# Eight-core fused polynomial-attention and quantised FFN block: GpSimd emptied, weights in rings of their own, int16 rounding, products transposed by DMA

**Profile.** How to read it: one execution, slowest core, us unless ns; L and a number is a source line. 1 busy time by engine, 2 the same in 40 slices (tenths; PEclk the granted TensorE clock), 3 DMA queues, 4 the chain that set the end, 5 groups by cost and what they waited for, 6 DMA issues and landing times.

```text
span 162.6 us, 1500 instructions; the slowest of 8 cores (156.9 to 162.6 us)
## 1 busy us (share of the span) xinstructions
PE 93.5 (58%) x498; PEld 54.0 (33%) x501; DVE 92.0 (57%) x156; ACT 62.4 (38%) x111; POOL 62.0 (38%) x64
## 2 busy tenths in 40 slices
PE   7689979800422766491000496399973688123693
PEld 2148868600211555370000142135431243010442
DVE  0579799400307999710020999527750718999712
ACT  3476698940111371431000666038790100713300
POOL 0142448000109999410002999402231029990000
PEclk9978999975555799969655579659999569965569
DMA  4899999998000000099600000087940000000003
GB/s 78 230 352 322 333 345 325 283 329 295 35 0 4 0 2 0 3 311 269 255 0 0 0 4 0 0 229 232 314 160 0 0 0 0 0 4 0 0 0 129
DMA packets 7511, 19.69 MB, mean 121 GB/s; under 512 B 912, under 2 KB 1552, under 8 KB 7504
## 3 DMA queue, kind: packets, MB, share of 16 engines
q1 hardware_dynamic: 7072, 19.53, 37.7%
q10 hardware_dynamic: 432, 0.07, 0.3%
HBM read 19.08 MB, written 0.52 MB: 121 GB/s over the span
## 4 chain that ended last, share of the span: by engine, by line
issue 38%; DVE 25%; POOL 14%; PE 9%; DMA 7%; ACT 4%; SPq 1%; POOLq 0%; DVEq 0%; ACTq 0%
DVE w_up_split L601 7%; DVE w_down_split L607 5%; DMA w_up_split<-in_w_s 5%; POOL w_down_split L429 4%; PE bank L829 4%; POOL w_down_split L407 3%; DVE w_bit L636 3%; POOL h_split L418 3%; DMA w_down_split<-in_w_poly 3%; PE bank L768 2%; DVE w_bit L634 2%; PE bank L754 2%; POOL w_bit_down_raw L429 2%; DVE term L658 1%; ACT w_up_split L470 1%
## 5 line engine op out<-in xcount | busy, mean ns | idle before, releaser
L754 PE MATMUL bank<-xT_split,w_up_split 128*128 128x256 f16 (+1 forms) x240 | 32.4, 298 | 24.3 <-DVE w_up_split L601 21.9
L754 PEld LDWEIGHTS bank<-xT_split,w_up_split 128*128 128x128 f16 (+1 forms) x240 | 25.8, 111 | 30.3 <-DVE w_up_split L601 12.5
L607 DVE SCALAR_TENSOR_TENSOR w_down_split<-w_down_split 128x512 f16<-128x512 f32 (+1 forms) x17 | 23.5, 1426 | 10.0 <-POOL w_down_split L407 9.9
L793 PE MATMUL bank<-w_down_split,h_split 128*128 128x512 f16 (+1 forms) x60 | 17.8, 451 | 11.5 <-DVE w_down_split L607 11.5
L601 DVE SCALAR_TENSOR_TENSOR w_up_split<-w_up_split 128x512 f16<-128x512 f32 (+1 forms) x22 | 18.8, 885 | 7.3 <-POOL w_up_split L399 6.8
L793 PE MATMUL bank<-w_down_split,term_split 128*128 128x512 f16 x42 | 11.5, 434 | 18.2 <-DVE w_down_split L607 18.1
L429 POOL TENSOR_SCALAR w_down_split<-w_down_split,r_w_mean 128x1376 f32<-128x1376 f32 x8 | 16.5, 2076 | 0.0
L407 POOL TENSOR_SCALAR w_down_split<-w_down_split 128x512 f16<-128x512 f32 (+1 forms) x10 | 6.9, 701 | 23.9 <-DMA w_down_split<-in_w_down 12.5
L619 DVE TENSOR_REDUCE w_abs_whole<-w_abs_total 128x1 f32<-128x4 f32 (+1 forms) x3 | 0.5, 157 | 25.9 <-POOL w_abs_total L424 25.9
L809 PE MATMUL bank<-w_bit,xqT 128*128 128x512 bf16 (+1 forms) x46 | 12.2, 422 | 4.8 <-DVE w_bit L636 3.9
L470 ACT ACTIVATE w_up_split<-w_up_split 128x512 f16<-128x512 f32 x13 | 7.9, 626 | 17.4 <-DVE w_up_split L601 13.8
(11 more groups left out here) (86 smaller groups left out, 139.0 us busy)
## 6 DMA issues: line engine op xcount, KB each, us to landing
w_up_split<-in_w_f SPq DMA_DIRECT2D x9, 512.0 KB, 16.4
w_down_split<-in_w_bg SPq DMA_DIRECT2D x4, 688.0 KB, 13.9
w_down_split<-in_w_bu SPq DMA_DIRECT2D x4, 688.0 KB, 21.1
w_down_split<-in_w_down SPq DMA_DIRECT2D x3, 768.0 KB, 11.8
w_down_split<-in_w_poly SPq DMA_DIRECT2D x3, 512.0 KB, 7.5
w_bit_down_raw<-in_w_bd SPq DMA_DIRECT2D x2, 768.0 KB, 10.6
w_bit_down_raw<-in_w_bd SPq DMA_DIRECT2D x2, 512.0 KB, 9.1
xin<-in_x SPq DMA_DIRECT2D x2, 256.0 KB, 5.0
```

The costliest lines, as they stand in the source:

```text
L607: nc.vector.scalar_tensor_tensor(slot(WD, u, 1)[0:rows, :], raw_words(WD, u)[0:rows, :], WS, slot(WD, u, 0)[0:rows, :], ALU.mult, ALU.subt ...
L754: ins = nc.tensor.matmul(to, slot(WF, u, wp, n * k, n), xT[:, xp, k, :], start=(k == 0 and wp == xp), stop=(k == KC - 1 and wp == 1))
L793: ins = nc.tensor.matmul(acc[t][:, :], a, slot(WD, u, wp)[0:rows, :], start=(u == 0 and ap == wp), stop=(u == ND - 1 and ap == 1))
```

**Starting point.**

| | before |
|---|---|
| time, median of 3 runs (range) | 165.36 us (165.09 to 167.51) |
| span of the profiled execution, slowest core (all cores) | 162.6 us (156.9 to 162.6) |
| busy: TensorE / VectorE / ScalarE / GpSimd | 93.5 / 92.0 / 62.4 / 62.0 us |
| chain that ended last, by engine | issue 38%, VectorE 25%, GpSimd 14%, TensorE 9%, DMA 7%, ScalarE 4% |
| loaded and stored by a core | 19.69 MB, mean 121 GB/s |
| mean granted TensorE clock, die 0 / die 1 | 0.790 / 0.720 |

**Reference program.**

```python
xn = layernorm(x)                                   # x: 2 x 1024 x 512
# branch 1: H=512, S=128, F=1248, G=6
approx_up = xn @ up_w.T
delta = xn @ gate_w.T - local_point
out = approx_up @ local_approx_output.T
for m in 1..6:                                      # terms of a polynomial in delta; m > 4 only where |delta| <= 2.5
    out += (delta**m / m! * approx_up) @ fuse_weight[:, :, m-1].T
out += (silu(xn @ ffn_gate_w.T) * (xn @ ffn_up_w.T)) @ ffn_down_w.T
# branch 2: I=1376, each weight matrix as sign-like values
w_q = clip(round(w / (mean(abs(w)) + eps)), -1, 1)  # mean over the whole matrix
xq = int4_quant(xn)                                 # clip(round(...), -8, 7), per token
inter = int8_quant(up * square(relu(gate)))         # clip(round(x * 127 / max|x|), -128, 127), per token
out2 = inter @ w_down_q.T
result = x + out + out2
```

**Change tried.** Raw and split weights get a ring or a place for each class: a ring of four raw and three split pairs for the up side, the same for the down side, and places for the raw gate/down and up matrices of branch 2. Loads are in one interleaved order, held back by the low split four groups earlier. Both units of a pair, or up to two down units, are split by one instruction each (ScalarE high, VectorE low). Rounding goes by conversion to int16 in place of the large constant, on VectorE and for four pieces on ScalarE. GpSimd keeps the two rstd powers, one copy, and the three all-reduces. The int8 products are transposed by DMA from SBUF to SBUF, not by TensorE with copies on ScalarE. Warm-up matmuls differ. The order of each engine's steps is new.

```diff
+S_AT = 1
+RAW_F, SPLIT_F = 4, 3
+RAW_D, SPLIT_D = 4, 3
+DG = [(0, 1), (1, 2), (3, 2), (5, 2), (7, 2), (9, 2), (11, 2), (13, 2), (15, 1), (16, 1)]
+HB = [(0, 1), (1, 2), (3, 2), (5, 2), (7, 2), (9, 1)]
+TB = [(0, 1), (1, 2), (3, 2), (5, 2)]
+DOWN_CHUNKS = [(0, 3), (3, 6), (6, 8), (8, 10), (10, 11)]
+ROUND_ACT = [(1, 0), (1, 1), (2, 0), (2, 1)]
+Q8T_PARTS = [(0, 6), (6, 11)]
+OUT_PARTS = [(0, 0, 512), (1, 0, 256), (1, 256, 512)]
...
 POOL_ORDER = [
-    ("rstd", 0), ("rstd", 1), ("ident_bf16",), ("w_hi", 2), ("w_hi", 3), ("w_hi", 5), ("w_hi", 7), ("term_lo", 0),
-    ("h_lo", 0), ("term_lo", 1), ("w_hi", 11), ("term_lo", 2), ("term_lo", 3), ("term_lo", 4), ("bit_total", GATE),
-    ("w_hi", 14), ("rounded", GATE, 0), ("rounded", GATE, 1), ("rounded", GATE, 2), ("w_hi", 19),
-    ("rounded", GATE, 3), ("w_hi", 20), ("w_hi", 21), ("subtracted", GATE, 3), ("term_lo", 5), ("h_lo", 1),
-    ("h_lo", 2), ("h_lo", 3), ("h_lo", 4), ("dw_hi", 0), ("bit_total", UP), ("h_lo", 5), ("dw_hi", 1),
-    ("rounded", UP, 0), ("rounded", UP, 1), ("rounded", UP, 2), ("rounded", UP, 3), ("term_lo", 6), ("h_lo", 6),
-    ("h_lo", 7), ("h_lo", 8), ("h_lo", 9), ("dw_hi", 7), ("dw_hi", 9), ("dw_hi", 10), ("dw_hi", 11), ("dw_hi", 12),
-    ("bit_total", DOWN), ("dw_hi", 13), ("dw_hi", 14), ("rounded", DOWN, 0), ("dw_hi", 16), ("rounded", DOWN, 1),
-    ("rounded", DOWN, 2), ("rounded", DOWN, 3), ("rounded", DOWN, 4), ("subtracted", DOWN, 0),
-    ("subtracted", DOWN, 2), ("subtracted", DOWN, 3),
+    ('rstd', 0), ('idb',), ('rstd', 1), ('bit_total', 0), ('bit_total', 1), ('bit_total', 2),
...
-        SHIFT = 4
-        WF = sb("w_up_split", [P, NU + SHIFT, 1024], F16)
-        WD = sb("w_down_split", [P, ND + SHIFT + 1, 1024], F16)
-        WB = sb("w_bit", [P, 2, KC * I], BF16)
-        WBD = sb("w_bit_down", [P, NI, H], BF16)
-        RAW = sb("w_bit_down_raw", [P, NI * H], F32)
-
-
-        region = WF[:, :, :].rearrange("p u c -> p (u c)").bitcast(F32)
...
+        RING_WORDS = (RAW_F + SPLIT_F) * 1024
+        LATE_WORDS = TT * I + TT * NI * P // 2 + TT * H + 2 * 512
+        region = sb("up_rings", [P, max(RING_WORDS, LATE_WORDS)], F32)
+        raw_f = region[:, 0:RAW_F * 1024].rearrange("p (s c) -> p s c", s=RAW_F)
+        split_f = region[:, RAW_F * 1024:RING_WORDS].bitcast(F16).rearrange("p (s h c) -> p s h c", s=SPLIT_F, h=2)
...
+        raw_d = sb("w_down_raw", [P, RAW_D, 2 * H], F32)
+        split_d = sb("w_down_split", [P, SPLIT_D, 2, 2 * H], F16)
+        raw_gd = sb("w_bit_raw_gate_down", [P, max(KC * I, NI * H)], F32)
+        raw_u = sb("w_bit_raw_up", [P, KC * I], F32)
+        WB = sb("w_bit", [P, 2, KC * I], BF16)
+        WBD = sb("w_bit_down", [P, NI * H], BF16)
...
+            def load_w(p):
+                j = FP[p]
+                if p >= RAW_F:
+                    sp.wait_ge(w_lo, p - RAW_F + 1)
+                if j == "s":
+                    src = w_s
+                elif j < NF - 1:
+                    src = w_f[:, 1024 * j:1024 * (j + 1)]
                 else:
-                    sp.dma_start(WF[:, first:first + 2, :].bitcast(F32)[:, :, 0:U_COLS[-1]],
-                                 w_f_tail.rearrange("p (u c) -> p u c", u=2)).then_inc(got_wf[j], 16)
+                    src = w_f_tail
...
+                    if k == 0:
+                        for i in range(KC):
+                            rounded(sp, GATE, i)
...
-            def load_d(n):
-                o, count = D_LOADS[n]
-                if n == 0:
-                    clipped(sp, GATE)
-                if n == FIRST_OVER_UP:
-                    clipped(sp, UP)
+            def load_d(g):
+                o, c = DG[g]
+                if g >= RAW_D:
+                    sp.wait_ge(d_lo, g - RAW_D + 1)
...
+                sp.wait_ge(q8_ready, t + 1)
+                for n, (c0, c1) in enumerate(Q8T_PARTS):
+                    sp.dma_start_transpose(q8T[:, t, c0:c1, :], q8[:, t, P * c0:P * c1]).then_inc(q8T_ready[t][n], 16)
...
-            def dw_hi(u):
-                rows = D_ROWS[u]
-                d_unit_got(pool, u)
-                if u >= SHIFT:
-                    pool.wait_ge(d_lo, u - SHIFT + 1)
-                nc.gpsimd.tensor_scalar(slot(WD, u, 0)[0:rows, :], raw_words(WD, u)[0:rows, :], WS, 0.0, ALU.mult,
-                                        ALU.add).then_inc(d_hi_pool, 1)
-
-            def term_lo(m):
-                pool.wait_ge(t_hi_ready, m + 1)
-                nc.gpsimd.tensor_tensor(t_s[:, 1, m, :], t32[:, m, :], t_s[:, 0, m, :],
-                                        ALU.subtract).then_inc(t_lo_ready, 1)
-
-            def h_lo(j):
...
-            def rounded(m, k):
-                raw, _, rows = BITS[m][k]
-                pool.wait_ge(bit_mean, BIT_MEANS * (m + 1))
-                nc.gpsimd.tensor_scalar(raw, raw, rw[0:rows, m:m + 1], MAGIC, ALU.mult, ALU.add).then_inc(bit_round, 1)
...
-            def subtracted(m, k):
-
-                raw, dst, _ = BITS[m][k]
-                pool.wait_ge(bit_round, BASE[m] + k + 1)
-                nc.gpsimd.tensor_scalar(dst, raw, -MAGIC, 1.0, ALU.add, ALU.mult).then_inc(bit_sub_pool, 1)
...
+            def high_w(p):
+                act.wait_ge(got_w[p], 16)
+                if p >= SPLIT_F:
+                    act.wait_ge(up_ready, p - SPLIT_F + 1)
+                nc.scalar.mul(split_pair(p, 0), raw_pair(p), WS).then_inc(w_hi, 1)
+
+            def high_d(g):
+                act.wait_ge(got_d[g], 16)
+                if g >= SPLIT_D:
+                    act.wait_ge(down_done, sum(DG[g - SPLIT_D]))
+                nc.scalar.mul(split_group(g, 0), raw_group(g), WS).then_inc(d_hi, 1)
...
+            def rounds(m, k):
+                raw, dst, rows = piece(m, k)
+                act.wait_ge(bit_mean, BIT_MEANS * (m + 1))
+                nc.scalar.activation(dst.bitcast(I16), raw, ACT.Copy, scale=rw[0:rows, m:m + 1]).then_inc(bit_round_act, 1)
...
+            def low_w(p):
+                dve.wait_ge(w_hi, p + 1)
+                nc.vector.scalar_tensor_tensor(split_pair(p, 1), raw_pair(p), WS, split_pair(p, 0), ALU.mult,
+                                               ALU.subtract).then_inc(w_lo, 1)
+
+            def low_d(g):
+                dve.wait_ge(d_hi, g + 1)
+                nc.vector.scalar_tensor_tensor(split_group(g, 1), raw_group(g), WS, split_group(g, 0), ALU.mult,
+                                               ALU.subtract).then_inc(d_lo, 1)
...
+            def rounds(m, k):
+                raw, dst, rows = piece(m, k)
+                dve.wait_ge(bit_mean, BIT_MEANS * (m + 1))
+                nc.vector.tensor_scalar(dst.bitcast(I16), raw, rw[0:rows, m:m + 1], 1.0, ALU.mult,
+                                        ALU.min).then_inc(bit_round_dve, 1)
+
+            def clip(m, k):
+                _, dst, _ = piece(m, k)
+                rounded(dve, m, k)
+                nc.vector.tensor_scalar(dst, dst.bitcast(I16), 1.0, -1.0, ALU.min, ALU.max).then_inc(bit_clip, 1)
...
+            def t_lo(b):
+                o, c = TB[b]
+                dve.wait_ge(t_hi_ready, b + 1)
+                nc.vector.tensor_tensor(t_s[:, 1, o:o + c, :], t32[:, o:o + c, :], t_s[:, 0, o:o + c, :],
+                                        ALU.subtract).then_inc(t_lo_ready, 1)
...
+            def q8_rounded(t):
+                dve.wait_ge(scale_v, SCALE * (t + 1))
+                nc.vector.tensor_scalar(q8[:, t, 0:I].bitcast(I16), prod[:, t, :], qs[:, t:t + 1], None,
+                                        ALU.mult).then_inc(q8_round, 1)
+
+            def q8_clipped(t):
+                dve.wait_ge(q8_round, t + 1)
+                dve.wait_ge(pad_zero, 2)
+                nc.vector.tensor_scalar(q8[:, t, 0:I], q8[:, t, 0:I].bitcast(I16), 127.0, -128.0, ALU.min,
+                                        ALU.max).then_inc(q8_ready, 1)
...
-            def q8_transposes(t):
-                lo, hi = (bank[6], bank[7]) if t == 0 else (bank[4], bank[5])
-                lo, hi = lo[:, :].bitcast(BF16), hi[:, :].bitcast(BF16)
-                pe.wait_ge(q8_v, 2 * (t + 1))
-                for c, (o, n) in enumerate(I_CHUNKS):
-                    to = lo[0:n, P * c:P * (c + 1)] if c < 8 else hi[0:n, P * (c - 8):P * (c - 7)]
-                    ins = nc.tensor.transpose(to, q8[:, t, o:o + n], idb[:, :])
-                ins.then_inc(q8_tp, 1)
...
+            for n in (512, 512, 512, 512, 256, 256, 256, 256):
+                nc.tensor.matmul(bank[7][:, 0:n], zeros[:, 0:128].bitcast(F32R), zeros[:, 0:n].bitcast(F32R), start=True, stop=True)
+            warm_up(6)
```

More of the change, by code:

```diff
@@ L108, in bass_kernel @@
     NM = G + 1
-    NU = 2 + 2 * NF
     ND = NM + NF
-    assert TT == 2 and H == 512 and local_point.shape[0] == P and TOK <= 256 and G == 6
+    assert TT == 2 and H == 512 and local_point.shape[0] == P and TOK <= 256 and G == 6 and NC == 3
+    FP = list(range(NF))
+    FP.insert(S_AT, "s")
+    NP = len(FP)
+    PAIR_OF = {j: p for p, j in enumerate(FP)}
```

(167 more changed lines are left out.)

367 lines of the change are left out of this document (109 added, 258 removed), and 9 rows, old and new, of tables (LOADS, PE_ORDER).

**Outcome.** The edit saved 39.8% of the run time.

| | before | after |
|---|---|---|
| time, median (range) | 166.11 us (165.09 to 167.51, 4 runs) | 99.58 us (99.36 to 100.18, 4 runs) |
| ratio after to before | | 0.6018, 95% interval 0.5981 to 0.6055 |
| span of the profiled execution (all cores) | 162.6 us (156.9 to 162.6) | 97.6 us (90.9 to 97.6) |
| busy: TensorE / VectorE / ScalarE / GpSimd | 93.5 / 92.0 / 62.4 / 62.0 us | 75.7 / 71.0 / 61.6 / 4.4 us |
| mean granted TensorE clock, die 0 / die 1 | 0.790 / 0.720 | 0.928 / 0.936 |

The account below looks back on a forecast made before the run. The prediction took waiting around GpSimd's all-reduces, not a single busy engine, to set the end. It summed 165.4 - 35 (stops) - 6 (VectorE sharing) - 8 (moved GpSimd work) + 2 (DMA transposes) = 118 us, range 106 to 132.

Parts of the forecast that it names:

- the main cause: Around GpSimd's three all-reduces: about 43 us of idle gaps from program changes go, 35 us of them counted on the path.
- The prediction kept one stop: At the all-reduces on GpSimd: the change back goes, and two of the three program changes forward should go too.
- VectorE beside GpSimd: VectorE's 17 low splits, slowed by sharing time with GpSimd, fall from 23.5 to 11.6 us; half shows, a gain of 6.
- The term of 8 us: GpSimd's own 23 us on the chain moves to quicker, batched work on ScalarE and VectorE, which fills them; gain of 8.
- the terms of 6 and 8: Gains of 6 us from VectorE no longer sharing time with GpSimd and 8 us from moving GpSimd's work to other engines.
- the down product of 6.57 us stays: At the end of the kernel, the down product of 6.57 us remains unchanged.
- The 2 us forecast for the transposes by DMA: At the end, transposes by DMA instead of TensorE with ScalarE's copies cost perhaps 2 us more.
- The strongest counter-case: New rings stall loads, about 7 us for half of some ten groups; all-reduce gaps stay; near 170 us; slower 0.03.

**Why the prediction fell short.**

The direction and the main cause were right. The amount was not: 118 us with a range from 106 to 132 was forecast, 99.6 us measured.

- **Main cause.** GpSimd's stops around the all-reduces. With the three all-reduces of the kernel before replaced by an ordinary GpSimd multiplication, and nothing else changed, the time fell from 165.2 to 121.7 us, by 43.5 of the 66.5 us. In the kernel before 5.9 to 12.9 us pass with GpSimd idle ahead of such an instruction and 6.8 to 7.7 us behind it. GpSimd's high splits, low halves and roundings queued behind them, so that twice all four engines stood still; on the chain of waits these stops add up to 40.4 us. The kernel after still has one stop, at its start: without all-reduces it takes 94.6 instead of 99.6 us. So between the two kernels the net is 43.5 - 5.0 = 38.5 us, where the prediction took 35.
- **That it is a change of program is a reading,** and the runs bear it out: three all-reduces in a row show no stop between them, and with ordinary instructions put back among them the stops came back and the time rose to 120.7 us (96.1 with the same work and no all-reduce). The Trainium skill, "GPSIMD Engine Reference", section 2.1 Instruction dispatch, gives about 6 us for the first call of freshly loaded code, with no visible instruction in the profile. The traces agree in kind: the gaps behind the all-reduces are 6.75 to 7.7 us and show nothing.
- **The start was not foreseen as the place of the one that stays.** The prediction kept one stop and looked for it at the all-reduces. It lies ahead of the first rstd, which runs at 13.67 us and at 5.93 without all-reduces; TensorE waits 7.9 us for it. Why it lies there is not shown: in the kernel before, the first rstd ran at 6.93 us, as soon as its input was there.
- **VectorE beside GpSimd: the effect is there, its price is not shown to be 6 us.** The prediction set 1426 ns, the mean of 17 low splits of 512 columns, against an undisturbed 684. But their median was 693 ns and the longest 7346: most were undisturbed, and the excess sat in those beside GpSimd's roundings. In the kernel after, the means are 1059 to 1195 ns for mostly 1024 columns. In the kernel before without all-reduces a clip that takes 519 ns undisturbed lasted 7.65 us beside a row of GpSimd roundings and subtractions. But giving the roundings to VectorE in three passes, without all-reduces, brought nothing (121.7 against 123.9 us, in part at a lower clock): VectorE's busy time stayed at 92 us, so what it no longer lost it spent on the new work. The Trainium skill, "SBUF — State Buffer", section "Who interferes with whom", calls this an exclusive lock on a port pair shared by the two engines. The 7.65 us fit that; whether VectorE stood still or crept on in that time a duration can't tell.
- **The term of 8 us for GpSimd's work moved to other engines** rested on estimates of 76 us busy for VectorE and 67 for ScalarE; they came to 71.0 and 61.6. Rounding by conversion to int16 takes VectorE 930 ns plus a clip of 511, and with it instead of the large constant in three passes 123.9 us became 113.4. From 121.7 us this is 8.3 us for leaving GpSimd and for int16 together, where the terms of 6 and 8 promised 14; the ten low halves of activations, put back on GpSimd in the kernel after without all-reduces, cost 1.5 us, within the spread.
- **The loads: no term for the memory layout.** This is the largest measured step that the prediction left out. It used the loads only as a stop that comes with GpSimd's, and spoke of the new rings as a danger. Holding the down loads back for the clipped up matrix, as the old shared buffer did, costs the kernel after 7.0 to 7.6 us (107.2 us).
- **The end: "the down product of 6.57 us stays" failed.** The 2 us forecast for the transposes by DMA were about right: from the clipped values to the product it is 4.4 us where it was 1.6. But behind them only 1.94 us of product are left on the chain. The part of the first token tile (2.55 us) now runs while the second is rounded, and the granted clock is 1.00, where the old product had 0.72 on average. Rounding on VectorE took 1.5 us where it was 2.9. Together the end is 3.2 us shorter (10.6 us against 13.8), where 2 more were forecast.
- **What stays open.** From 113.4 us (no all-reduces, int16 on VectorE, old layout and orders) to 94.6 us (the kernel after without all-reduces) are 18.8 us. The down loads' wait (7.6) and the end (3.2) account for 10.8 if they add up; the other 8 us, among batched splits, high splits and low halves off GpSimd, the interleaved orders, the new warm-up matmuls and the other wait of the loads, were not told apart. A higher granted clock is in all of it: over the whole change TensorE's busy time fell from 93.5 to 75.7 us, in part because 22 transposes left it (2.7 us).

So the 18.6 us between the forecast gain of 47 and the 65.6 from 165.2 to 99.6 us are made up of 3.5 for the stops, 7.6 for the loads, 5.2 for the end and 8.0 not told apart, less the 5.7 that the terms of 6 and 8 had too much against what was measured.

The strongest counter-case of the prediction, that the new rings stall the loads and the time ends near 170 us, did not occur: the queue of the loads waits 32 us in total for low splits (20.8 for up, 11.4 for down), yet the DMA row of the page stands at 7 to 9, mostly 9, from 20 to 70 us.

**What to carry to other kernels.**

When several engines are idle together and the rows say "issue" on both sides of a rare GpSimd instruction, price the stop twice for each occurrence, and keep ordinary work off that engine behind it; one line exchanged (an ordinary multiplication instead of the all-reduce) measured it here at 43.5 us of 165. After such a common stop is removed, what it hid can become the next limit, here VectorE's rounding passes (10.5 us) and a load that waited for a shared buffer (7.0 to 7.6), so a forecast needs terms for them too. Moving work off a disturbed engine to a full one (VectorE was 77% busy) paid here only together with a cheaper form of that work. And a mean that lies far above the undisturbed time is looked up by its median and its longest before it is multiplied by the count.

**What the runs showed of the hardware that was not expected.**

- A VectorE instruction can last through most of a row of seven GpSimd instructions: 7.65 us for a bf16 clip of 128x1376 that takes 519 ns undisturbed.
- GpSimd needs 5591 ns to round 128x1376 float32 to int16, and 2076 ns to do it by the large constant into float32; VectorE 930 ns to int16.
- With all-reduces in the kernel after, the first of which runs at 38.35 us, an ordinary GpSimd instruction at the start came late: rstd at 13.67 instead of 5.93 us.
- A DMA transpose of half a token tile's products from SBUF to SBUF takes 2.6 to 2.9 us from issue to landing, while TensorE and VectorE are free for other work.
